# Longer input rows per transfer, and a mix moved ahead of conversions, in a sparse-feature network on one core

## What was changed

The transfers are made longer and fewer. In the first group tiles 8 to 40 come in two transfers of 16 tiles where there were four of 8; in the second and third groups tiles 0 to 32 come in two of 16 where there were four of 8. A partition's row in such a transfer is 32 KB where it was 16 KB. In the last group half tiles 0 to 40 come in 16, 16 and 8 where there were five transfers of 8. Units, checks of the first three groups and weights are as they were; the check of a piece of the last group covers the longer piece. The four operations of the third group's mix stand ahead of the last group's first conversion; they were behind conversions 1 and 3, two at a time.

```diff
-CUTS = (0, 8, 16, 24, 32, 40, 48, 56, 62, 67, 70, 73, 75, 77, 78, 79, 80)
+CUTS = (0, 16, 32, 40, 48, 56, 62, 67, 70, 73, 75, 77, 78, 79, 80)
...
-MIX_AFTER = (1, 3)
...
 FIRST_CUTS = (0, 4, 8, 16, 24, 32, 40)
+FIRST_LOAD_CUTS = (0, 4, 8, 24, 40)
...
 PART_CUTS = (0, 8, 16, 24, 32, 36, 40)
-WHOLE_PARTS = PARTS[:-2] + [(PART_CUTS[-3], PART_CUTS[-1])]
+LOAD_CUTS = (0, 16, 32, 36, 40)
+LOADS = list(zip(LOAD_CUTS, LOAD_CUTS[1:]))
+WHOLE_LOADS = LOADS[:-2] + [(LOAD_CUTS[-3], LOAD_CUTS[-1])]
+def load_of(tile, loads):
+    return [a <= tile < b for a, b in loads].index(True)
...
-            for k, (a, b) in enumerate(FIRST):
+            for k, (a, b) in enumerate(FIRST_LOADS):
...
-                for c, (a, b) in enumerate(PARTS if r == FULL - 1 else WHOLE_PARTS):
+                for c, (a, b) in enumerate(LOADS if r == FULL - 1 else WHOLE_LOADS):
                     tiles_free(r, b)
...
-                    act.wait_ge(x_landed[c], 16 * r)
+                    act.wait_ge(x_landed[load_of(a, LOADS)], 16 * r)
...
-                    if UT * u in PART_CUTS:
-                        dve.wait_ge(x_landed[PART_CUTS.index(UT * u)], 16 * r)
+                    if UT * u in LOAD_CUTS:
+                        dve.wait_ge(x_landed[LOAD_CUTS.index(UT * u)], 16 * r)
...
             g = FULL - 1
+            dve.wait_ge(unit_used, UNITS * FULL)
+            for i in range(4):
+                mix(i, g, ft[:, g], g * GR, GR)
             for j, (a, b, k) in enumerate(HALF_UNITS):
                 dve.wait_ge(piece_landed[k], 16)
                 convert(UNITS * FULL + j, j % BUFFERS, HC * a, HC * b)
-                if j in MIX_AFTER:
-                    if j == MIX_AFTER[0]:
-                        dve.wait_ge(unit_used, UNITS * FULL)
-                    for i in range(2):
-                        mix(2 * MIX_AFTER.index(j) + i, g, ft[:, g], g * GR, GR)
```

More of the change, by code:

```diff
@@ L83 @@
 FIRST = list(zip(FIRST_CUTS, FIRST_CUTS[1:]))
+FIRST_LOAD_CUTS = (0, 4, 8, 24, 40)
+FIRST_LOADS = list(zip(FIRST_LOAD_CUTS, FIRST_LOAD_CUTS[1:]))
 PART_CUTS = (0, 8, 16, 24, 32, 36, 40)
 PARTS = list(zip(PART_CUTS, PART_CUTS[1:]))
-WHOLE_PARTS = PARTS[:-2] + [(PART_CUTS[-3], PART_CUTS[-1])]
+LOAD_CUTS = (0, 16, 32, 36, 40)
[3 more added lines that the diff above has]
+    return [a <= tile < b for a, b in loads].index(True)
 CHECKS = len(FIRST) + (FULL - 1) * len(PARTS) + len(PIECES)
@@ L147, in half_bank @@
             return ft[:, FULL + h, 0:HC]
-        x_landed = [sem(f"x_landed{c}") for c in range(len(PARTS))]
-        first_landed = [sem(f"first_landed{k}") for k in range(len(FIRST))]
+        x_landed = [sem(f"x_landed{c}") for c in range(len(LOADS))]
+        first_landed = [sem(f"first_landed{k}") for k in range(len(FIRST_LOADS))]
         piece_landed = [sem(f"piece_landed{k}") for k in range(len(PIECES))]
@@ L261, in _ @@
             for k, (a, b) in enumerate(FIRST):
-                act.wait_ge(first_landed[k], 16)
+                act.wait_ge(first_landed[load_of(a, FIRST_LOADS)], 16)
                 if k >= 2:
@@ L368, in _ @@
             nc.vector.memset(ones_col[:, :], 1.0).then_inc(ones_set, 1)
-            nc.vector.memset(mixed[:, 0:1], 0.0).then_inc(x_landed[len(PARTS) - 1], 16)
+            nc.vector.memset(mixed[:, 0:1], 0.0).then_inc(x_landed[len(LOADS) - 1], 16)
             def split_weights(i):
@@ L434, in _ @@
                     split_weights(u // (WT // UT))
-                if UT * u in FIRST_CUTS:
-                    dve.wait_ge(first_landed[FIRST_CUTS.index(UT * u)], 16)
+                if UT * u in FIRST_LOAD_CUTS:
+                    dve.wait_ge(first_landed[FIRST_LOAD_CUTS.index(UT * u)], 16)
                 convert(u, u % BUFFERS, UNIT * u, UNIT * (u + 1), u >= BUFFERS)
```

## The program it belongs to

```python
w = w_in @ W_ft + b_ft          # w_in, b_in: 1024 x 5128 f32, W_ft: 5128 x 128
b = b_in @ W_ft + b_ft
l0 = us * concatenate([w, b], axis=1) + them * concatenate([b, w], axis=1)
l0 = clip(l0, 0.0, 1.0)
l1 = clip(l0 @ W1 + b1, 0.0, 1.0)   # 256 -> 32
l2 = clip(l1 @ W2 + b2, 0.0, 1.0)   # 32 -> 32
return l2 @ Wo + bo                 # 32 -> 1
```

## Where the time went without the edit

| what | before |
| --- | --- |
| median of 3 runs (lowest to highest) | 119.09 us (118.78 to 119.18) |
| the profiled execution's own time, its span | 118.52 us, 116.7 us |
| TensorE, VectorE, ScalarE busy | 81%, 68%, 67% of the span |
| DMA read, mean rate over the span | 44.75 MB, 384 GB/s |
| DMA share in 35 to 100 us | 1.00 to 1.01 |
| granted TensorE clock, 10 to 20 us, 20 to 35 us, 35 to 110 us | 0.73, 0.84, 1.00 |
| head steps of the third group, between half units of the last (timeline) | 0.74, 0.58, 0.40 us |
| from the last transfer's issue to the end | the last input transfer is issued at 98.3 us, the output at 114.65 us |

### Profiler output for the unedited kernel

The page is one execution under the profiler, slowest core; times in us unless marked ns, Lnnn a source line. Parts: engine busy times, 40 slices in busy tenths (PEclk is TensorE's granted clock), DMA queues, the critical chain, the costliest instruction groups (busy, mean ns, idle before and its releaser), DMA issues.

```text
span 116.7 us, 1573 instructions
## 1 busy us (share of the span) xinstructions
PE 94.3 (81%) x516; PEld 72.1 (62%) x516; DVE 79.2 (68%) x151; ACT 78.4 (67%) x69; POOL 4.9 (4%) x15
## 2 busy tenths in 40 slices
PE   0049257899888895999989698999999999999951
PEld 0045044676555583767568465676689889899930
DVE  1449282999999997472744797456658955796561
ACT  0333061958759594875959669596998887799900
POOL 1266000000000000000000000000000000000000
PEclk9999955579999999999999999999999999999995
DMA  3999999999999999999999999999999999999100
GB/s 73 430 455 399 444 427 438 432 421 416 438 449 416 421 427 424 427 421 433 433 427 421 427 438 427 427 410 416 424 424 421 413 421 421 414 403 366 41 0 10
DMA packets 5279, 44.85 MB, mean 384 GB/s; under 512 B 612, under 2 KB 1144, under 8 KB 2072
## 3 DMA queue, kind: packets, MB, share of 16 engines
q1 hardware_dynamic: 5048, 44.57, 91.4%
q10 hardware_dynamic: 224, 0.19, 0.5%
HBM read 44.75 MB, written 0.00 MB: 384 GB/s over the span
## 4 chain that ended last, share of the span: by engine, by line
DMA 50%; PE 28%; DVE 13%; issue 5%; SPq 2%; ACT 0%; DVEq 0%; ACTq 0%
DMA x_ring<-x_main 50%; PE ft L284 13%; PE ft L285 12%; DVE x_unit L387 7%; DVE w_low L381 2%; PE bc L295 1%; SPq L196 1%; DVE mixed L413 1%; PE bc L305 1%; DVE w_high L380 1%; SPq L195 1%; PE bc L309 1%; PE bc L312 1%; DVE by_side L406 1%; DVE by_side L377 1%
## 5 line engine op out<-in xcount | busy, mean ns | idle before, releaser
L259 ACT ACTIVATE low_copy<-x_ring 128x2048 uint8<-128x2048 uint16 (+6 forms) x34 | 75.0, 2208 | 29.9 <-DMA x_ring<-x_main 27.0
L284 PE MATMUL ft<-x_unit,w_high 128*128 128x512 f32 (+1 forms) x200 | 71.8, 375 | 11.2 <-DVE x_unit L387 10.9
L285 PE MATMUL ft<-x_unit,w_low 128*128 128x512 f32 (+1 forms) x200 | 68.6, 359 | 0.0
L387 DVE CAST x_unit<-x_ring 128x1024 fp32r<-128x1024 f32 (+3 forms) x85 | 53.9, 681 | 21.1 <-DMA x_ring<-x_main 15.3
L284 PEld LDWEIGHTS ft<-x_unit,w_high 128*128 128x128 f32 x200 | 39.2, 196 | 24.5 <-issue 8.6
L285 PEld LDWEIGHTS ft<-x_unit,w_low 128*128 128x128 f32 x200 | 39.4, 197 | 4.5
L292 PE MATMUL ft<-xr_sb,small_sb 32*128 32x512 f32 (+1 forms) x10 | 2.1, 945 | 7.3 <-DMA xr_sb<-x_rem 7.3
L381 DVE TENSOR_TENSOR w_low<-w_sb,by_side 128x512 fp32r<-128x512 f32 x10 | 6.8, 684 | 0.0
L259 ACT ACTIVATION_READ_ACCUMULATOR low_copy<-x_ring 128x1 f32 (+1 forms) x34 | 6.4, 187 | 0.0
L377 DVE TENSOR_SCALAR by_side<-w_sb 128x512 uint32<-128x512 uint32 x10 | 4.2, 418 | 3.2 <-DMA w_sb<-w_main 3.2
L292 PEld LDWEIGHTS ft<-xr_sb,small_sb 32*128 32x128 f32 x10 | 1.2, 312 | 7.5 <-issue 7.3
(11 more groups left out here) (24 smaller groups left out, 15.9 us busy)
## 6 DMA issues: line engine op xcount, KB each, us to landing
x_ring<-x_main SPq DMA_DIRECT2D x13, 2048.0 KB, 21.1
x_ring<-x_last SPq DMA_DIRECT2D x7, 1024.0 KB, 18.5
x_ring<-x_main SPq DMA_DIRECT2D x4, 1024.0 KB, 16.4
w_sb<-w_main SPq DMA_DIRECT2D x1, 2048.0 KB, 11.0
x_ring<-x_last SPq DMA_DIRECT2D x1, 768.0 KB, 19.9
x_ring<-x_last SPq DMA_DIRECT2D x2, 384.0 KB, 20.4
x_ring<-x_last SPq DMA_DIRECT2D x1, 640.0 KB, 20.1
w_sb<-w_main SPq DMA_DIRECT2D x1, 512.0 KB, 3.9
```

The source lines that it names most:

```text
L259: nc.scalar.activation(low_copy[:, buf, 0:b - a], low, ACT.Copy, accum_out=place).then_inc(checked, 1)
L284: nc.tensor.matmul(bank, w_high[:, w0 + t], x[:, t], start=False, stop=False)
L285: mm = nc.tensor.matmul(bank, w_low[:, w0 + t], x[:, t], start=False, stop=stop and t == tiles - 1)
L387: nc.vector.tensor_copy(x_unit[:, buf, 0:b - a], x_ring[:, a:b]).then_inc(converted, 1)
```

## Measured

Slower: a run takes 6.3% more time than it did.

The changed kernel takes 126.75 us (median of 6 runs, 125.45 to 128.36); the kernel before, run beside it, takes 118.93 us. That is 7.8 us slower, a ratio of 1.063, with a 95% interval of 1.058 to 1.068.

What follows compares the result with a forecast made beforehand. The DMA queue was taken to bound the kernel until about 100 us, TensorE from about 95.5 us. The last matmul moved from 110.78 to 116.4 us: +5.6 us on the span, a little taken off, gave 124.4 us, range 122.5 to 126.0.

Steps and rivals of the forecast that it cites:

- What bounds the kernel: Whole kernel: the DMA queue bounds it until about 100 us; behind the mix, from about 95.5 us, TensorE is the bound.
- The longer rows: Transfers up to the third group's tile 32: 32 KB rows bring it about 0.5 us sooner, at 79.2 instead of 79.69 us.
- the prediction's way to a faster kernel: Third group: longer rows land tile 32 some 6 us earlier, near 74 us, giving about 118.3 us; chance of faster 0.04.
- The third group's end: TensorE, third group: 24 tiles arriving together take 12.0 us from about 79.95, ending at 92.0 us instead of 88.5.
- The idle time: TensorE before the last group: wait 0.2, mix 2.5, first conversion 0.7, then 0.15 us; it stands still until about 95.5 us.
- The last group: TensorE from about 95.5 us: 160 matmuls take 19.2 us and head steps 1.7 us; last matmul at 116.4 us.
- The clock: TensorE behind the idle time: no loss counted, all 160 matmuls of the last group taken at 0.12 us each.
- The last group's pieces: Last group's transfers: all data has landed by then, so the shorter transfers at the end no longer help; no time counted.
- ScalarE's backlog: ScalarE: it gets a backlog but has over 1 us to spare at the end and should catch up.

## Review

### Why the prediction was right in kind and too small

The main cause of the 7.8 us is lateness of TensorE, made by two parts of the change. The third group's two transfers of 16 tiles let 24 tiles begin only when the second has landed (79.7 us), so that TensorE ends that group at 93.1 us instead of 88.5; with those transfers alone put back to 8 tiles the changed kernel takes 123.3 us instead of 126.75, and made long alone in the kernel before they bring it from 118.9 to 123.8 us. The mix ahead of every cast then leaves TensorE idle for 3.17 us; with the mix alone put back the changed kernel takes 122.86 us, and moved alone it brings the kernel before from 118.8 to 122.2 us.

The forecast named both losses and gave 124.4 us, in a range up to 126.0. The step that failed is the pace of TensorE behind the idle time: the forecast went on there at full clock, and the clock fell. Two more of its terms were right in kind and too small by 0.8 to 0.9 us each.

- **What bounds the kernel.** The prediction had the transfer queue as the bound until about 100 us. In the kernel before, TensorE is the bound from 80.4 us: from there to its last matmul at 110.65 us it never stands still for 0.4 us, and the chain of waits is on TensorE but for 88.7 to 92.9 us, where it runs over VectorE's mix and casts. Data that land sooner behind 80 us bring nothing, and each us that TensorE comes later is one at the end. The sum did treat TensorE as the bound behind the mix, so this error cost no direction.
- **The longer rows.** Half a us was credited to 32 KB rows by tile 32 of the third group. The rate bears it out: there 16 tiles land 9.65 us behind the 16 before in 32 KB rows (70.08 to 79.73 us), and 9.79 us in 16 KB rows (69.90 to 79.69 us), which over 24 MB would be an estimated 0.8 us. But the landing itself came at 79.73 us, not 79.2. The sum started from 79.69 us in one trace of the kernel before; with the same transfers up to there and only the mix moved, that tile landed at 80.18 us, and in the five traces with long rows in the first two groups between 79.53 and 79.73 us. A landing near 74 us, on which the prediction's way to a faster kernel rested, is out. At the stream's end the rows show too: from 107 to 110 us about 0.23 MB still came in, against 0.42 MB before (180 and 26 GB/s in 1 and 2 us, against 309 and 56), some 0.5 us of transfer. It lies off the path.
- **The third group's end.** Forecast 92.0 us, measured 92.9 to 93.1. The landing was half a us too early in the sum, and 24 tiles with two head steps (the small layers of the group before) took 12.5 us instead of 12.0 (80.46 to 92.94 us, with TensorE kept busy during the mix). The Trainium skill (DMA: Bandwidth & Descriptors, Why a DMA increments its semaphore by 16 and not by 1) says that only the full count of 16 means that all data have landed. The kernel waits for that count, and the trace shows what it costs: tiles of the third group that were cast from 65.0 us before stay unused until 70.0 us.
- **The idle time.** VectorE mixes before it casts anything for the last group. Forecast 3.5 us from the third group's end to the next matmul; measured 3.3 us (93.1 to 96.46 us). This term held.
- **The last group.** Forecast 20.9 us for 160 matmuls and three head steps, measured 21.7 us at full clock (96.27 to 117.94 us, with TensorE kept busy during the mix): the head steps took 2.3 us with their edges instead of 1.7, and the first matmul behind the idle time and the end of the group about 0.1 us more each.
- **The clock.** This term the sum put at nothing. In the traced execution the granted clock fell to half behind the idle time (0.53 in the next 5 us), and the first 26 matmuls took 5.7 us (96.46 to 102.16 us) where at full clock they take 3.2. With matmuls on idle data filling that time the clock stayed at 1.00 and the kernel took 125.57 us: the fall is worth 1.2 us of the median, and without it the time would lie inside the forecast's range. The traced execution of the kernel before took 118.52 us; with the 5.6 us that the prediction's steps add, what its terms were mis-sized by (0.9 and 0.8 us more, 0.2 less) and these 1.2 us, it comes to 126.8 us, against 126.75 measured.
- **The last group's pieces** were said not to matter, as all data have landed by then. In the changed kernel that is so. But with the other two parts taken back the kernel took 120.75 us, 1.8 us more than before, since the first piece of 16 half tiles landed at 89.39 us and TensorE waited for it. The three costs (4.9 us for the third group's long transfers alone, 3.5 for the mix alone, 1.8 for this rest) add up to 10.2 us, not 7.8: the late TensorE of the changed kernel hides the 1.8 us, and for the other 0.6 us no run shows the cause.
- **ScalarE's backlog** caught up as forecast: its last sum started at 110.25 us, 10 us ahead of the last mix.

What stays open is when the clock falls. After the same 3.17 us of idle time it fell in two profiles and stayed at full in one.

### What to carry to other kernels

A longer transfer makes all its tiles wait for its last one. Before joining transfers, ask which engine ends last: here it was no longer the transfers from 80 us on, so a stream that ended 0.5 us sooner was worth nothing, and third-group tiles that could not be begun cost 3.5 us. Work that needs the end of one stage belongs behind the first conversions of the next, so that the matmul engine has something to go on with; an idle time there costs itself, and sometimes the clock behind it too.

### What the runs showed of the hardware

The clock's fall is not settled by the length of the idle time alone. After 3.17 us of it the granted clock was 0.53 over 95 to 100 us (changed kernel), 0.84 over 93 to 103 us (changed kernel with the third group's transfers put back to 8 tiles) and 1.00 over 93 to 103 us (kernel before with the mix moved alone). Nor was the cost of a fall the same: some 26 matmuls ran at the lower clock in the first, about 2.5 us, and some 16 in the second, about 1.5 us. After a shorter one, of 2.1 us before the matmul at 70.85 us, it was 0.83 over 70 to 80 us in the changed kernel and 1.00 with TensorE kept busy during the later mix, though both kernels do the same up to there.

With rows of 32 KB 16 tiles (4 MB) followed the 16 before them by 9.63 to 9.65 us in four traces, and with rows of 16 KB by 9.79 and 9.81 us in two; the whole stream, with longer pieces in the last group too, ended about half a us in 107 sooner. One landing moves by as much between two executions with the same transfers up to it (79.69 and 80.18 us).
